# Combine weights of the expert stage: spreading products on TensorE replaced by transfers that repeat each row over the partitions

## The chip, the core and the metric

The kernel runs on one core of a Trainium2 chip, as a single launch. The metric is the device time of an execution in microseconds (us). The kernel before has a median of 749.16 us over three runs (748.51 to 760.14). A trace of one profiled execution says where its time goes.

## What is computed

The input is a batch of 2 sequences of 1024 tokens with 128 features, float32. Two layers follow each other. The first has causal attention with 16 heads over a latent of 32 and a feed-forward part with six small routed experts; the second has attention in windows of 64 tokens and then a mixture of experts, run twice. Only this last part is touched by the change:

```python
for _ in range(LOOPS):                       # 2
    zn = _rmsnorm(z, norm_w)
    x = zn.reshape(T, D)                     # 2048 tokens, 128 features
    combine = _combine_weights(x, w_macro, w_micro)      # [T, 8]
    h = jax.nn.silu(jnp.einsum('td,efd->tef', x, w1))    # 8 experts, 256 hidden
    y = jnp.einsum('tef,edf->ted', h, w2)
    mixed = jnp.einsum('ted,te->td', y, combine)
    z = z + mixed.reshape(B, S, D)
```

`combine` has a weight for every token and expert. It comes from softmaxes over four groups and the two experts of each, where the best two groups and the best expert in each are kept.

## The kernel before

Features lie on the 128 partitions and tokens along the free axis, in four chunks of 512 tokens. The program is written engine by engine: each engine has its own list of instructions in a fixed order, and semaphores hold an engine until another has done its part. Nothing is scheduled by a compiler, so an instruction that waits holds all that is behind it on its engine or queue.

The expert stage starts at about 520 us. It has 2 loops x 4 chunks x 8 experts = 64 units, numbered u; the pass q = u // 8 is one chunk in one loop and e = u % 8 is the expert. Products are done in float16 with the operands split into a high and a low half, three matmuls in place of one. A unit goes through these steps:

- `first_product(u)`, TensorE, L896 to L909: six matmuls of 512 columns into one of two halves of the PSUM tile stT. It runs three units ahead (AHEAD).
- `silu(u)`, ScalarE, L1196 to L1199: PSUM to the SBUF tile hid.
- `spread_weights(u)`, TensorE, L911 to L918: one matmul of a constant selection matrix (`spread`, 104 x 8 x 128, float16) with the weights `cT16` of the chunk. Its result in the PSUM bank bankY is row e of the combine weights, repeated on all 128 partitions. bankY is a single buffer: the next product waits until VectorE has used the last one (hid_w). It is issued two units ahead, after `first_product(u + 3)`.
- `weigh_hidden(u)`, VectorE, L1613 to L1618: hid times bankY, in place, 1024 columns. It waits for the silu and for the spreading product.
- `hidden_high(u)`, ScalarE, L1201 to L1204: the float16 high half into hidh. The low half is a subtraction, on VectorE for even u (`hidden_low`, L1620 to L1623) and on GpSimd for odd u (L521 to L524).
- `second_product(u)`, TensorE, L920 to L933: six matmuls that add up over the eight experts of a pass in one of two PSUM banks. After a pass, `add_mixed` on VectorE (L1575 to L1580) adds the sum to z.

The combine weights of a chunk are worked out on VectorE from small products of TensorE (`logits`, L872; `route` in five steps, L1535), in the layout tokens x experts. `turn_weights` (TensorE, L880 to L886) transposes them to 8 rows in the PSUM bank bankM. `weights_high` (ScalarE, L1165 to L1167) copies them to rows 0 to 7 of cT16 as float16, and `weights_low` (VectorE, L1508 to L1514) writes what is left over to rows 96 to 103. bankM is shared with the logits, a variance and the transposed output, so the next user waits until weights_low is done (semaphore c_lo). The weights of two chunks are ready ahead of the first unit; those of each further half (two chunks, 16 units) are made while the half before is worked on: TensorE and ScalarE do the turn and the move at steps 11 and 14 of it.

GpSimd builds the selection matrix at the start (L420, L429, L436) and zeroes cT16 at L496. SyncE (L346 to L392) issues all transfers: inputs, the placing of the first layer's queries into q_st (`place_queries`, L366 to L375, slices of 32 partitions to 32 partitions), the expert weights w1 and w2 (L387, L388), and at the end four stores of the output, each of which waits for its rows. Between 381 us and the first store it has nothing to do.

Of the kernel before, what the change touches and what calls it, by code (L numbers as in the profile page):

```python
# [11 lines left out]
F16 = mybir.dt.float16  # L12
# [103 lines left out]
def program(nc, a, out):  # L116
    with ExitStack() as ctx:
        def sb(name, shape, dt=F32):
            return ctx.enter_context(nc.sbuf_tensor(name, shape, dt))
# [55 lines left out]
        spread = sb("spread", [104, E1, P], F16)  # L175
# [3 lines left out]
        def sa(name, shape, dt=F32):  # L179
# [49 lines left out]
        kx = sb("kx", [P, 2, 2, NH, WIN])  # L229
        vw = sb("vw", [P, 2, 2, P])  # L230
        mx = sb("mx", [P, 2, NH])
        sub = sb("sub", [P, 2, NH, WIN])
        pw = sb("pw", [P, 2, NH, WIN])
        pT = sb("pT", [P, 2, NH // 2 * P])
        inv_w = sb("inv_w", [P, 2, P])
        w1 = sb("w1", [P, E1 * F1])
        w2 = sb("w2", [P, E1 * F1])
# [3 lines left out]
        cT16 = sb("cT16", [104, T], F16)  # L241
# [24 lines left out]
            "xn", "xn_hi", "xn_lo", "logits", "exp_in", "exp_out", "weights_ready", "cw_turned", "c_hi", "c_lo", "pre", "act",  # L266
            "hid_w", "hid_hi", "hid_lo_even", "hid_lo_odd", "y", "cb", "z")}
# [78 lines left out]
        def _(sp):  # L346
# [40 lines left out]
            sp.dma_start(w1[:], a["w1"]).then_inc(W["w12_loaded"], 16)  # L387
            sp.dma_start(w2[:], a["w2"]).then_inc(W["w12_loaded"], 16)  # L388
# [6 lines left out]
        def _(pool):  # L395
# [24 lines left out]
            pool.memset(spread[:], 0.0).then_inc(W["pchain"], 1)  # L420
# [3 lines left out]
            pool.wait_ge(W["pchain"], 5)  # L424
# [4 lines left out]
            pool.affine_select(out=spread[:], in_=spread[:], compare_op=ALU.not_equal, fill=1.0, base=0,  # L429
                               pattern=[[-1, E1], [0, P]], channel_multiplier=1).then_inc(W["pchain"], 1)  # L430
            pool.affine_select(out=ones_eo[:], in_=ones_eo[:], compare_op=ALU.is_ge, fill=0.0, base=0,
                               pattern=[[-WIN, 2], [0, HD1]], channel_multiplier=1).then_inc(W["pchain"], 1)
            pool.wait_ge(W["pchain"], 9)
            pool.affine_select(out=head_of[:], in_=head_of[:], compare_op=ALU.is_ge, fill=0.0, base=HD1 - 1,
                               pattern=[[HD1, NH]], channel_multiplier=-1).then_inc(W["pchain"], 1)
            pool.affine_select(out=spread[:], in_=spread[:], compare_op=ALU.not_equal, fill=1.0, base=-96,  # L436
                               pattern=[[-1, E1], [0, P]], channel_multiplier=1).then_inc(W["pchain"], 1)
# [58 lines left out]
            pool.memset(cT16[0:96, :], 0.0).then_inc(W["consts_b"], 1)  # L496
# [30 lines left out]
        def _(pe):  # L527
# [247 lines left out]
            pe.wait_ge(W["pchain"], 14)  # L775
# [81 lines left out]
            def var(k, c):  # L857
                pe.wait_ge(N["squared"], norm_count(k, "squared", c + 1))
                if k < 5:

                    pe.wait_ge(N["ln"], norm_count(k, "ln", c + 1) - 2)
                    to = quad[2 + c % 2]
                elif c % 2 == 0:
                    pe.wait_ge(E["c_lo"], NC + c)
                    to = bankM[:]
                else:

                    pe.wait_ge(E["z"], c + 1)
                    to = bank[1][:]
                mm(to, mean_w[:], sq[:, c * CH:(c + 1) * CH], start=True, stop=True).then_inc(N["var"], 1)  # L870

            def logits(k, h):  # L872
                pe.wait_ge(E["xn"], NC * k + 2 * h + 2)
                need(pe, E["c_lo"], NC * k + 2 * h)
                for i in range(NT // 2):
                    at = (NT // 2 * h + i) * P
                    m = mm(bankM[:, i * 12:(i + 1) * 12], xc[:, at:at + P], wrT[:], start=True, stop=True)
                m.then_inc(E["logits"], 1)

            def turn_weights(k, c):  # L880
                pe.wait_ge(E["weights_ready"], 2 * k + c // 2 + 1)
                if c % 2:
                    pe.wait_ge(E["c_lo"], NC * k + c)
                for i in range(4):
                    m = pe.transpose(bankM[0:E1, i * P:(i + 1) * P], wts[:, 4 * (c % 2) + i, :], identf[:])
                m.then_inc(E["cw_turned"], 1)  # L886
# [23 lines left out]

            def spread_weights(u):  # L911

                q, e = u // E1, u % E1
                cs = slice(q % NC * CH, (q % NC + 1) * CH)
                if e == 0:
                    pe.wait_ge(E["c_lo"], q + 1)
                need(pe, E["hid_w"], u)
                mm(bankY[:], spread[:, e, :], cT16[:, cs], start=True, stop=True).then_inc(E["cb"], 1)  # L918
# [35 lines left out]
            spread_weights(0)  # L954
            first_product(2)
            spread_weights(1)

            for u in range(UNITS):
                k, h, s = next_half(u)
                if s == 1 and k == 1:  # L960
                    var(5, 2 * h)
                    var(5, 2 * h + 1)
                if s == 4:
                    logits(k, h)
                if u + AHEAD < UNITS:
                    first_product(u + AHEAD)
                if u + 2 < UNITS:
                    spread_weights(u + 2)
                if s in (11, 14):
                    turn_weights(k, 2 * h + s // 14)  # L970
                if u in OUT_AT:
                    turn_out(OUT_AT.index(u))
                second_product(u)
# [3 lines left out]
        def _(act):  # L977
# [110 lines left out]
            for dst, src in ((w1h, w1), (w2h, w2)):  # L1088
                A(dst[:, 0, :], src[:], ACT.Copy, scale=UP).then_inc(W["w_hi"], 1)
# [75 lines left out]
            def weights_high(k, c):  # L1165
                act.wait_ge(E["cw_turned"], NC * k + c + 1)
                A(cT16[0:E1, c * CH:(c + 1) * CH], bankM[0:E1, :], ACT.Copy).then_inc(E["c_hi"], 1)  # L1167
# [25 lines left out]
            act.wait_ge(W["consts_b"], 2)  # L1193
            weights_high(0, 0)
            weights_high(0, 1)
# [10 lines left out]
            for u in range(UNITS + 2):  # L1206
# [13 lines left out]
                if s in (11, 14):  # L1220
                    weights_high(k, 2 * h + s // 14)
# [23 lines left out]
        def _(dve):  # L1245
# [179 lines left out]
            dve.wait_ge(W["pchain"], 14)  # L1425
# [25 lines left out]
            for n, (dst, src) in enumerate(((w1h, w1), (w2h, w2))):  # L1451
                dve.wait_ge(W["w_hi"], n + 1)
                V.scalar_tensor_tensor(out=dst[:, 1, :], in0=src[:], scalar=UP, in1=dst[:, 0, :],
                                       op0=ALU.mult, op1=ALU.subtract).then_inc(W["w_lo"], 1)
# [172 lines left out]
            for u in range(UNITS):  # L1627
# [12 lines left out]
                if s in (12, 15):  # L1640
                    weights_low(k, 2 * h + s // 15)
# [44 lines left out]
```

## Time and profile before

| What | us |
|---|---|
| Median of three runs | 749.16 |
| Lowest and highest run | 748.51, 760.14 |
| Profiled execution, its own time | 755.39 |
| Profiled execution, span from first to last instruction | 753.7 |
| TensorE busy in the span | 646.2 |
| VectorE busy | 452.7 |
| ScalarE busy | 458.2 |
| GpSimd busy | 353.5 |
| From the first matmul of first_product to the last start of weigh_hidden | 523.4 to 742.0 |

In the profile TensorE's matmuls are PE and its weight loads PEld, VectorE is DVE, ScalarE ACT, GpSimd POOL and SyncE SP; SPq is its queue of transfers. Line numbers are those of the kernel. A row gives the tile that is written, `<-`, and the tiles that are read. Matmul records overlap, since matmuls are pipelined. "Idle before" is the time in which the engine waited ahead of an instruction, with what ended the wait. PEclk is the granted TensorE clock as a share of 2.4 GHz, and the DMA share is the mean busy share of the core's sixteen transfer engines.

### The profile page before, as it was taken

The page shows a single profiled execution, that of the slowest core. Times are in us where ns is not written, and L with a number is a line of the kernel's source. Part 1 is how long each engine was busy: PE and PEld are TensorE (multiplying, and loading weights), DVE is VectorE, ACT ScalarE, POOL GpSimd, SP SyncE. Part 2 cuts the span into 40 slices and gives each one's busy share as a digit, 9 for nine tenths or more (in the row PEclk, how much of TensorE's full clock was granted, in tenths as well). Part 3 has the DMA queues.
Part 4 walks back from the last instruction along what each step waited for, and adds up shares of the span by engine and source line. Part 5 has one row for each costly group of instructions (what it writes and reads, how often), then busy time and mean ns, then how long its engine had stood idle before and what let it go on. Part 6 is the DMA issues. An engine that isn't in the chain of part 4 may idle for free.

```text
span 753.7 us, 11202 instructions
## 1 busy us (share of the span) xinstructions
PE 646.2 (86%) x4178; PEld 256.6 (34%) x4178; DVE 452.7 (60%) x540; ACT 458.2 (61%) x803; POOL 353.5 (47%) x358
## 2 busy tenths in 40 slices
PE   5997678889999999998887779986989798789996
PEld 4542122222222222222243335532434333343442
DVE  0547565666676667550055748875687477568674
ACT  1446365757576666668544636665775876775773
POOL 4017246777777776777810077500333233223343
PEclk9879599999999999999996979996999999999999
DMA  8011307000000000000020000000000000000000
GB/s 194 1 43 43 85 1 162 9 2 1 1 2 1 2 2 2 1 2 1 1 111 1 0 1 0 1 1 0 1 0 1 1 0 1 0 1 1 14 15 28
DMA packets 11969, 13.83 MB, mean 18 GB/s; under 512 B 3488, under 2 KB 8080, under 8 KB 11536
## 3 DMA queue, kind: packets, MB, share of 16 engines
q1 hardware_dynamic: 11920, 13.18, 7.2%
q8 instruction: 30, 0.49, 0.3%
q14 instruction: 19, 0.16, 0.1%
HBM read 5.77 MB, written 1.05 MB: 9 GB/s over the span
## 4 chain that ended last, share of the span: by engine, by line
PE 57%; DVE 19%; ACT 11%; issue 7%; POOL 4%; DMA 1%; SPq 0%; POOLq 0%; ACTq 0%; DVEq 0%
PE bankY L681 7%; PE stT L907 7%; PE bank L665 7%; PE bank L931 7%; ACT probs L1034 5%; DVE part_max L1332 5%; PE bankM L696 4%; DVE hid L1617 3%; PE stT L632 3%; PE stT L800 3%; PE stT L636 2%; DVE hidh L1622 2%; POOL hidh L523 2%; DVE row_max L1339 1%; PE bank L821 1%
## 5 line engine op out<-in xcount | busy, mean ns | idle before, releaser
L1332 DVE TENSOR_REDUCE part_max<-stT 128x4 f32<-128x2048 f32 (+2 forms) x80 | 147.8, 1864 | 84.1 <-PE stT L636 52.8
L523 POOL TENSOR_TENSOR hidh<-hid,hidh 128x1024 f16<-128x1024 f32 x32 | 76.0, 2376 | 184.0 <-ACT hidh L1204 184.0
L1034 ACT ACTIVATE probs<-bank 128x512 f32<-128x512 f32 (+2 forms) x256 | 112.1, 491 | 58.4 <-PE bank L665 55.2
L665 PE MATMUL bank<-q_st,lat 97*128 97x512 f16 (+3 forms) x384 | 106.0, 338 | 16.5 <-ACT probs L1034 7.9
L1617 DVE TENSOR_TENSOR hid<-bankY,hid 128x1024 f32<-128x1024 f32 x64 | 78.3, 1223 | 64.4 <-PE bankY L918 56.8
L931 PE MATMUL bank<-hidh,w2h 128*128 128x512 f16 x384 | 94.3, 382 | 19.2 <-DVE hidh L1622 10.5
L907 PE MATMUL stT<-xnh,w1h 128*128 128x512 f16 x384 | 95.1, 385 | 0.0
L1204 ACT ACTIVATE hidh<-hid 128x1024 f16<-128x1024 f32 x64 | 67.1, 1049 | 16.9 <-DVE hid L1617 16.6
L479 POOL TENSOR_TENSOR probs<-probs 128x768 f32<-128x768 f32 (+1 forms) x32 | 67.1, 2098 | 21.2 <-PE bankY L681 21.2
L1199 ACT ACTIVATE hid<-stT 128x1024 f32<-128x1024 f32 x64 | 65.0, 1016 | 17.8 <-PE stT L907 17.7
L665 PEld LDWEIGHTS bank<-q_st,lat 97*128 97x128 f16 x384 | 28.3, 97 | 120.4 <-ACT probs L1034 70.3
L479 POOL TENSOR_TENSOR hT<-hT,probs 128x1024 f32<-128x1024 f32 (+1 forms) x32 | 49.0, 1544 | 28.5 <-PE bankY L681 27.3
L681 PE MATMUL bankY<-probs,latO 128*32 128x512 f32 (+2 forms) x512 | 55.7, 507 | 5.2 <-POOL probs L466 5.1
L931 PEld LDWEIGHTS bank<-hidh,w2h 128*128 128x128 f16 x384 | 35.4, 98 | 69.9 <-DVE hidh L1622 18.7
L515 POOL TENSOR_TENSOR kx<-sq,head_of 128x512 f32<-128x512 f32 x32 | 34.0, 1084 | 49.7 <-ACT sq L1105 49.4
L907 PEld LDWEIGHTS stT<-xnh,w1h 128*128 128x128 f16 x384 | 38.1, 100 | 46.2 <-issue 3.2
L479 POOL TENSOR_TENSOR rstd<-rstd,probs 128x256 f32<-128x256 f32 (+1 forms) x32 | 40.3, 1270 | 12.8 <-PE bankY L681 11.6
L466 POOL TENSOR_SCALAR_AFFINE_SELECT probs<-probs 128x256 f32<-128x256 f32 x80 | 31.8, 413 | 26.3 <-ACT probs L1034 26.3
L1622 DVE TENSOR_TENSOR hidh<-hid,hidh 128x1024 f16<-128x1024 f32 x32 | 39.0, 1219 | 2.9 <-ACT hidh L1204 2.7
L1034 ACT ACTIVATE hT<-bank 128x512 f32<-128x512 f32 (+1 forms) x64 | 28.1, 494 | 20.0 <-PE bank L665 20.0
L1034 ACT ACTIVATE rstd<-bank 128x256 f32<-128x256 f32 (+1 forms) x64 | 28.2, 488 | 15.1 <-PE bank L665 14.5
L1327 DVE TENSOR_REDUCE part_max<-stT 128x8 f32<-128x2048 f32 x8 | 18.3, 2294 | 11.8 <-PE stT L636 11.8
(271 smaller groups left out, 950.9 us busy)
## 6 DMA issues: line engine op xcount, KB each, us to landing
q_st<-xc SPq DMA_DIRECT2D x8, 256.0 KB, 4.9
w<-in_w SPq DMA_DIRECT2D x2, 1024.0 KB, 5.9
x_rows<-in_x SPq DMA_DIRECT2D x4, 256.0 KB, 5.0
q_st<-q_hi SPq DMA_DIRECT2D x16, 64.0 KB, 2.0
q_st<-q_hi SPq DMA_DIRECT2D x8, 128.0 KB, 2.5
q_st<-sq SPq DMA_DIRECT2D x4, 256.0 KB, 5.2
out<-x_rows SPq DMA_DIRECT2D x4, 256.0 KB, 2.3
wmod<-in_wmod SPq DMA_DIRECT2D x2, 384.0 KB, 5.0
```

The source lines that it names most:

```text
L479: pool.tensor_tensor(a, a, b, ALU.add).then_inc(S["sums_ready"], 1)
L523: pool.tensor_tensor(hidh[:, u % HH, 1, :], hid[:, u % HB, :], hidh[:, u % HH, 0, :], ALU.subtract)\
L665: mm(bank[e % 2][:, 0:CH - q0], lat[0:97, bq * L + kb * P:bq * L + (kb + 1) * P], q_st[0:97, GR * g + j, c * CH + q0:(c + 1) * CH], start= ...
L681: m = mm(bankY[C0 * j:C0 * j + C0, q0:CH], latO[:, g // GR * QB + kb, :], probs_of(t)[:, j, 0:CH - q0], start=(kb == 0), stop=(kb == 4 * c ...
L907: m = mm(stT[:, u % 2, f * CH:(f + 1) * CH], w1h[:, wp, at:at + P], xnh[:, xp, cs], start=(t == 0), stop=(t == 2))
L931: m = mm(bank[q % 2][:], w2h[:, wp, at:at + P], hidh[:, u % HH, hp, f * CH:(f + 1) * CH], start=(e == 0 and n == 0), stop=(e == E1 - 1 and ...
L1034: A(probs_of(t)[:, j, 0:width], bank[e % 2][:, 0:width], ACT.Exp).then_inc(S["exp_done"], 1)
L1199: A(hid[:, u % HB, :], stT[:, u % 2, :], ACT.Silu, scale=1.0 / UP).then_inc(E["act"], 1)
L1204: A(hidh[:, u % HH, 0, :], hid[:, u % HB, :], ACT.Copy).then_inc(E["hid_hi"], 1)
L1332: last = V.tensor_reduce(part_max[:, :, u:u + 1], heads_max[:, :, at:at + width], AX.X, ALU.max)
L1617: V.tensor_tensor(h2, bankY[:].unsqueeze(1).broadcast_to([P, 2, CH]), h2, ALU.mult)\
L1622: V.tensor_tensor(hidh[:, u % HH, 1, :], hid[:, u % HB, :], hidh[:, u % HH, 0, :], ALU.subtract)\
```

## The change

The spreading product is left out, with its selection matrix and the split of the combine weights into halves. ScalarE now moves the turned weights from bankM to SBUF in float32 (`move_weights`, into rows 0 to 7 of the tile wxT, under the name cT32), and this move alone frees bankM (cw_moved in place of c_hi and c_lo). For each pass SyncE then issues eight transfers, one for each expert: row e of the chunk, 512 float32 in one partition, is read 128 times and written to the 128 partitions of a tile. The tiles for the repeated rows are two buffers of 8 x 512 float32 per partition: one takes the place of the float32 expert weights w1 and w2, which are used up by then, the other that of window tiles of the attention (kx, sub, pw), which become views of it. The transfers of pass q wait for the move of its weights and, from the third pass on, until all units of pass q - 2 are weighted. Each of the 16 buffer rows has its own semaphore. `weigh_hidden` waits for its row's transfer and multiplies hid by the row in SBUF. ScalarE's move in the second loop also waits until the old weights have been used.

The core of the diff (left out are the allocation and building of `spread`, the zeroing of cT16, the numbers of a counting semaphore that follow from it, and `[:]` behind names that have become views):

```diff
@@ -226,19 +225,21 @@
...
         qw = sb("qw", [P, 2, P])
-        kx = sb("kx", [P, 2, 2, NH, WIN])
+        cb1 = sb("cb1", [P, E1, CH])
+        kx = cb1[:, 0:4, :].rearrange("p (q w) (h k) -> p q w h k", q=2, h=NH)
         vw = sb("vw", [P, 2, 2, P])
         mx = sb("mx", [P, 2, NH])
-        sub = sb("sub", [P, 2, NH, WIN])
-        pw = sb("pw", [P, 2, NH, WIN])
+        sub = cb1[:, 4:6, :].rearrange("p q (h k) -> p q h k", h=NH)
+        pw = cb1[:, 6:8, :].rearrange("p q (h k) -> p q h k", h=NH)
         pT = sb("pT", [P, 2, NH // 2 * P])
         inv_w = sb("inv_w", [P, 2, P])
-        w1 = sb("w1", [P, E1 * F1])
-        w2 = sb("w2", [P, E1 * F1])
+        w12 = sb("w12", [P, 2, E1 * F1])
+        w1, w2 = w12[:, 0, :], w12[:, 1, :]
         w1h = sb("w1h", [P, 2, E1 * F1], F16)
...
         xnh = sb("xnh", [P, 2, T], F16)
-        cT16 = sb("cT16", [104, T], F16)
+        cT32 = wxT[0:E1, :]
+        cbw = [w12[:].rearrange("p n (a t) -> p (n a) t", t=CH), cb1[:]]
         hid = sb("hid", [P, HB, 2 * CH])
@@ -263,8 +264,9 @@
...
         E = {n: sem("e_" + n) for n in (
-            "xn", "xn_hi", "xn_lo", "logits", "exp_in", "exp_out", "weights_ready", "cw_turned", "c_hi", "c_lo", "pre", "act",
-            "hid_w", "hid_hi", "hid_lo_even", "hid_lo_odd", "y", "cb", "z")}
+            "xn", "xn_hi", "xn_lo", "logits", "exp_in", "exp_out", "weights_ready", "cw_turned", "cw_moved",
+            "pre", "act", "hid_w", "hid_hi", "hid_lo_even", "hid_lo_odd", "y", "z")}
+        cw_spread = [[sem(f"e_cw_spread{slot}_{e}") for e in range(E1)] for slot in range(2)]
         x_final = sem("x_final")
@@ -384,8 +386,16 @@
...
             sp.wait_ge(S["x_updated"], NG)
-            sp.dma_start(w1[:], a["w1"]).then_inc(W["w12_loaded"], 16)
-            sp.dma_start(w2[:], a["w2"]).then_inc(W["w12_loaded"], 16)
+            sp.dma_start(w1, a["w1"]).then_inc(W["w12_loaded"], 16)
+            sp.dma_start(w2, a["w2"]).then_inc(W["w12_loaded"], 16)
+            for q in range(2 * NC):
+                c = q % NC
+                sp.wait_ge(E["cw_moved"], q + 1)
+                if q >= 2:
+                    sp.wait_ge(E["hid_w"], E1 * (q - 1))
+                for e in range(E1):
+                    sp.dma_start(cbw[q % 2][:, e, :], cT32[e:e + 1, c * CH:(c + 1) * CH].unsqueeze(1).broadcast_to([1, P, CH]))\
+                        .then_inc(cw_spread[q % 2][e], 16)
             for c in range(NC):
@@ -861,7 +865,7 @@
...
                 elif c % 2 == 0:
-                    pe.wait_ge(E["c_lo"], NC + c)
+                    pe.wait_ge(E["cw_moved"], NC + c)
                     to = bankM[:]
@@ -871,7 +875,7 @@
...
                 pe.wait_ge(E["xn"], NC * k + 2 * h + 2)
-                need(pe, E["c_lo"], NC * k + 2 * h)
+                need(pe, E["cw_moved"], NC * k + 2 * h)
                 for i in range(NT // 2):
@@ -880,7 +884,7 @@
...
                 if c % 2:
-                    pe.wait_ge(E["c_lo"], NC * k + c)
+                    pe.wait_ge(E["cw_moved"], NC * k + c)
                 for i in range(4):
@@ -907,15 +911,6 @@
...
                 m.then_inc(E["pre"], 1)
-
-            def spread_weights(u):
-
-                q, e = u // E1, u % E1
-                cs = slice(q % NC * CH, (q % NC + 1) * CH)
-                if e == 0:
-                    pe.wait_ge(E["c_lo"], q + 1)
-                need(pe, E["hid_w"], u)
-                mm(bankY[:], spread[:, e, :], cT16[:, cs], start=True, stop=True).then_inc(E["cb"], 1)
@@ -951,9 +946,7 @@
...
             first_product(1)
-            spread_weights(0)
             first_product(2)
-            spread_weights(1)
@@ -964,8 +957,6 @@
...
                     first_product(u + AHEAD)
-                if u + 2 < UNITS:
-                    spread_weights(u + 2)
                 if s in (11, 14):
@@ -1162,9 +1153,11 @@
...
-            def weights_high(k, c):
+            def move_weights(k, c):
                 act.wait_ge(E["cw_turned"], NC * k + c + 1)
-                A(cT16[0:E1, c * CH:(c + 1) * CH], bankM[0:E1, :], ACT.Copy).then_inc(E["c_hi"], 1)
+                if k:
+                    act.wait_ge(E["hid_w"], E1 * (c + 1))
+                A(cT32[:, c * CH:(c + 1) * CH], bankM[0:E1, :], ACT.Copy).then_inc(E["cw_moved"], 1)
@@ -1190,9 +1183,8 @@
...
             inv_root(4, 3)
-            act.wait_ge(W["consts_b"], 2)
-            weights_high(0, 0)
-            weights_high(0, 1)
+            move_weights(0, 0)
+            move_weights(0, 1)
             def silu(u):
@@ -1218,7 +1210,7 @@
...
                 if s in (11, 14):
-                    weights_high(k, 2 * h + s // 14)
+                    move_weights(k, 2 * h + s // 14)
                 if u - AHEAD - 1 in OUT_AT:
@@ -1505,14 +1497,6 @@
...
-            def weights_low(k, c):
-                cs = slice(c * CH, (c + 1) * CH)
-                dve.wait_ge(E["c_hi"], NC * k + c + 1)
-                if k == 0 and c == 0:
-                    dve.wait_ge(W["consts_b"], 2)
-                V.tensor_tensor(cT16[96:104, cs], bankM[0:E1, :], cT16[0:E1, cs], ALU.subtract)\
-                    .then_inc(E["c_lo"], 1)
-
             def both(*ins):
@@ -1608,13 +1592,11 @@
...
             rms(0, 3)
-            weights_low(0, 0)
-            weights_low(0, 1)
             def weigh_hidden(u):
                 dve.wait_ge(E["act"], u + 1)
-                dve.wait_ge(E["cb"], u + 1)
+                dve.wait_ge(cw_spread[u // E1 % 2][u % E1], 16 * (u // (2 * E1) + 1))
                 h2 = hid[:, u % HB, :].rearrange("p (f t) -> p f t", f=2)
-                V.tensor_tensor(h2, bankY[:].unsqueeze(1).broadcast_to([P, 2, CH]), h2, ALU.mult)\
+                V.tensor_tensor(h2, cbw[u // E1 % 2][:, u % E1, :].unsqueeze(1).broadcast_to([P, 2, CH]), h2, ALU.mult)\
                     .then_inc(E["hid_w"], 1)
@@ -1637,8 +1619,6 @@
...
                     route(k, h, ROUTE_AT.index(s))
-                if s in (12, 15):
-                    weights_low(k, 2 * h + s // 15)
                 if u in OUT_AT:
```

## Rows read from the trace of the kernel before

**Rows 1.** The page: busy time by engine, and the chain that ended last by engine.

```profile
PE 646.2 (86%) x4178; PEld 256.6 (34%) x4178; DVE 452.7 (60%) x540; ACT 458.2 (61%) x803; POOL 353.5 (47%) x358
...
PE 57%; DVE 19%; ACT 11%; issue 7%; POOL 4%; DMA 1%; SPq 0%; POOLq 0%; ACTq 0%; DVEq 0%
```

**Rows 2.** Busy time in stretches of the expert stage (with PEclk, DMA share, GB/s).

```profile
523.40:742.50 219.10, 197.73 (x910) 88.10 (x909) 149.33 (x212) 156.68 (x169) 73.92 (x31) 0.99 0.01 4
720.00:740.00 20.00, 20.00 (x96) 9.19 (x95) 14.27 (x13) 14.84 (x16) 7.04 (x4) 1.00 0.05 14
```

**Rows 3.** Waits from 520 us on: us in total, times, longest us.

```profile
DVE hid L1617 <- PE bankY L918: 56.8, 40, 3.5
...
PEld bank L931 <- DVE hidh L1622: 18.7, 21, 1.8
...
ACT hidh L1204 <- DVE hid L1617: 16.6, 27, 1.2
PEld bank L931 <- POOL hidh L523: 13.7, 12, 2.3
```

**Rows 4.** The spreading product's line, L918: duration ns min/median/max, starts.

```profile
L918 PE MATMUL bankY<-cT,spread x64: 381/381/634, 527.2 to 741.5; 104*128 104x512 f16 x64
```

**Rows 5.** The weighting on VectorE, L1617: duration, starts.

```profile
L1617 DVE TENSOR_TENSOR hid<-bankY,hid x64: 1216/1225/1225, 527.6 to 742.0; 128x1024 f32<-128x1024 f32 x64
```

**Rows 6.** Timeline, begin of the expert stage: start us, us, instruction, idle before.

```profile
521.13 0.59 ACT L1167 ACTIVATE cT<-bankM 8x512 f16<-8x512 f32 x1 [1.57 <-PE bankM L885]
521.75 0.68 DVE L1513 TENSOR_TENSOR cT<-bankM,cT 8x512 f16<-8x512 f32 x1 [1.12 <-ACT cT L1167]
...
522.58 1.01 PE L885 MATMUL bankM<-identf,wts 128*8 128x128 f32 x4 [1.54 <-DVE cT L1513]
...
527.16 0.38 PE L918 MATMUL bankY<-cT,spread 104*128 104x512 f16 x1
...
527.65 1.23 DVE L1617 TENSOR_TENSOR hid<-bankY,hid 128x1024 f32<-128x1024 f32 x1 [2.71 <-PE bankY L918]
```

**Rows 7.** Timeline, end of the kernel.

```profile
742.03 1.23 DVE L1617 TENSOR_TENSOR hid<-bankY,hid 128x1024 f32<-128x1024 f32 x1 [0.55 <-PE bankY L918]
...
750.96 0.37 SPq L391 DMA_DIRECT2D out<-x_rows  x1
```

**Rows 8.** The page's DMA issues: count, KB each, us from issue to landing.

```profile
q_st<-xc SPq DMA_DIRECT2D x8, 256.0 KB, 4.9
w<-in_w SPq DMA_DIRECT2D x2, 1024.0 KB, 5.9
...
q_st<-neg_max SPq DMA_DIRECT2D x8, 8.0 KB, 1.8
```

**Rows 9.** Two stretches with full DMA queues: columns as in rows 2.

```profile
384.00:387.50 3.50, 3.50 (x9) 1.48 (x9) 0.71 (x2) 2.88 (x5) 0.00 (x0) 1.00 0.99 419
117.00:132.00 15.00, 13.97 (x110) 3.45 (x108) 8.03 (x6) 8.19 (x21) 8.85 (x16) 0.91 0.96 198
```

**Rows 10.** SyncE's queue in the second of these stretches.

```profile
115.38 0.60 SPq L374 DMA_DIRECT2D q_st<-xc  x1
...
120.29 2.71 SPq L374 DMA_DIRECT2D q_st<-xc  x2
```

**Rows 11.** Timeline: GpSimd's share of the low halves, alone and beside VectorE.

```profile
531.90 2.13 POOL L523 TENSOR_TENSOR hidh<-hid,hidh 128x1024 f16<-128x1024 f32 x1 [45.37 <-ACT hidh L1204]
...
556.75 1.22 DVE L1622 TENSOR_TENSOR hidh<-hid,hidh 128x1024 f16<-128x1024 f32 x1
556.80 3.16 POOL L523 TENSOR_TENSOR hidh<-hid,hidh 128x1024 f16<-128x1024 f32 x1 [3.23 <-ACT hidh L1204]
```

**Rows 12.** Timeline: GpSimd's constants at the start.

```profile
4.89 0.95 POOL L420 MEMSET spread<- 104x1024 f16 x1
...
21.17 0.41 POOL L444 COPY wv_eo<-wqkv 128x64 f32<-128x64 f32 x2 [11.87 <-DMA rb<-in_rb]
```

More of the change, by code:

```diff
@@ L174, in program @@
         wrT = sb("wrT", [P, NGR + E1])
-        spread = sb("spread", [104, E1, P], F16)
         attn = ExitStack()
@@ L419, in _ @@
             pool.memset(head_of[:], 1.0).then_inc(W["pchain"], 1)
-            pool.memset(spread[:], 0.0).then_inc(W["pchain"], 1)
             pool.memset(wv_eo[:], 0.0).then_inc(W["pchain"], 1)
             pool.memset(ones_eo[:], 1.0).then_inc(W["pchain"], 1)
-            pool.wait_ge(W["pchain"], 5)
+            pool.wait_ge(W["pchain"], 4)
             pool.affine_select(out=earlier[:], in_=earlier[:], compare_op=ALU.is_ge, fill=0.0, base=-1,
@@ L428, in _ @@
                                pattern=[[-HD1, NH]], channel_multiplier=1).then_inc(W["pchain"], 1)
-            pool.affine_select(out=spread[:], in_=spread[:], compare_op=ALU.not_equal, fill=1.0, base=0,
-                               pattern=[[-1, E1], [0, P]], channel_multiplier=1).then_inc(W["pchain"], 1)
             pool.affine_select(out=ones_eo[:], in_=ones_eo[:], compare_op=ALU.is_ge, fill=0.0, base=0,
                                pattern=[[-WIN, 2], [0, HD1]], channel_multiplier=1).then_inc(W["pchain"], 1)
-            pool.wait_ge(W["pchain"], 9)
+            pool.wait_ge(W["pchain"], 7)
             pool.affine_select(out=head_of[:], in_=head_of[:], compare_op=ALU.is_ge, fill=0.0, base=HD1 - 1,
                                pattern=[[HD1, NH]], channel_multiplier=-1).then_inc(W["pchain"], 1)
-            pool.affine_select(out=spread[:], in_=spread[:], compare_op=ALU.not_equal, fill=1.0, base=-96,
-                               pattern=[[-1, E1], [0, P]], channel_multiplier=1).then_inc(W["pchain"], 1)
             pool.affine_select(out=ones_eo[:], in_=ones_eo[:], compare_op=ALU.is_ge, fill=0.0, base=WIN - 1,
@@ L495, in _ @@
             pool.memset(wx[:, :, 0:R0], 1.0).then_inc(W["consts_b"], 1)
-            pool.memset(cT16[0:96, :], 0.0).then_inc(W["consts_b"], 1)
             pool.wait_ge(N["h"], norm_count(2, "h", h2_count))
@@ L774, in _ @@
             norm(2, lambda e, c: e.wait_ge(W["x_ffn"], c + 1), True)
-            pe.wait_ge(W["pchain"], 14)
+            pe.wait_ge(W["pchain"], 11)
             mm(bank[0][:, 2 * P:2 * P + 1], owT[:], bqkv[:, 2:3], start=True, stop=True)\
@@ L1088, in _ @@
             for dst, src in ((w1h, w1), (w2h, w2)):
-                A(dst[:, 0, :], src[:], ACT.Copy, scale=UP).then_inc(W["w_hi"], 1)
+                A(dst[:, 0, :], src, ACT.Copy, scale=UP).then_inc(W["w_hi"], 1)
             for c in range(NC):
@@ L1424, in _ @@
             dve.wait_ge(W["exp_out"], 1)
-            dve.wait_ge(W["pchain"], 14)
+            dve.wait_ge(W["pchain"], 11)
             softmax_out(pr[:, :, 0:E0].unsqueeze(2), 1)
@@ L1452, in _ @@
                 dve.wait_ge(W["w_hi"], n + 1)
-                V.scalar_tensor_tensor(out=dst[:, 1, :], in0=src[:], scalar=UP, in1=dst[:, 0, :],
+                V.scalar_tensor_tensor(out=dst[:, 1, :], in0=src, scalar=UP, in1=dst[:, 0, :],
                                        op0=ALU.mult, op1=ALU.subtract).then_inc(W["w_lo"], 1)
```

## The prediction

> **What bounds the kernel now.** I read the page first: TensorE is busy 86% of the span and carries 57% of the chain that ended last, VectorE 19% [rows 1]. That mixes stages, so the next view is the busy time of the expert stage alone, from the first expert product at 523.4 us to the last weighting at 742.5 us. TensorE is busy 197.73 of 219.10 us there, ScalarE 156.68, VectorE 149.33, GpSimd 73.92, and the transfers do almost nothing, a share of 0.01. In one of its last stretches TensorE is full: 96 matmuls in 20.00 us, 0.208 us for each [rows 2]. So a matmul costs 0.21 us of TensorE's time there, although its own record is 0.381 us long, since neighbours overlap [rows 4]. The third view is who waited for whom: VectorE waited 56.8 us for the spreading product, and TensorE waited for the low halves from VectorE (18.7 us) and from GpSimd (13.7 us) [rows 3]. The stage is bound by TensorE's work plus these stalls. The transfers are idle, and it is to them that the change gives work.
>
> **What is taken away.** There are 64 spreading products [rows 4] of 0.208 us: 64 x 0.208 = 13.3 us of TensorE's time, on the path wherever TensorE is full. With them goes VectorE's wait on them (56.8 us), most of which is slack: without it the weighting waits for the next thing, which is the silu on ScalarE or the landing of a transfer. The eight subtractions for the low half of the weights go (0.68 us each on VectorE, 5.5 us together), beside TensorE's work but for the first pair, behind which the second turn of the weights waits [rows 6]: 0.7 us earlier, and what is then late is the weighting. GpSimd loses its three instructions on the spread matrix at the start and the zeroing of the halves; it then stands idle 11.87 us until a load, so these cost and give nothing [rows 12].
>
> **What is added.** Each of eight chunk passes now issues eight transfers on SyncE, 64 in all. Each reads 512 float32 of one partition (2 KB) 128 times and writes 256 KB. The price of such a transfer decides everything, and no row shows one with a single source partition. The rows bound it:
> - Low end: weights from HBM over all 128 partitions run at 419 GB/s with the transfer engines 0.99 busy [rows 9]. 262 KB at that rate is 0.63 us.
> - The nearest in kind: the query placements, also 256 KB, SBUF to SBUF in 2 KB pieces, but from 32 partitions to 32 partitions. They run at 198 GB/s with the engines 0.96 busy [rows 9], that is 1.32 us each.
> - High end: if rate goes with the number of partitions read, one gets 198/32 = 6.2 GB/s, 42 us each.
>
> The pair of rows 9 is what I build on. The sixteen engines are as busy in one stretch as in the other and move less than half as much, so in the query placements they stand waiting for the memory's side. 419/16 = 26.2 GB/s is one engine's share; 198 GB/s is the share of 7.6 engines. I read this as 32 partitions lying behind about eight paths, each as wide as one engine. One partition then lies behind one path, and the sixteen engines queue at it: 262 KB / 26.2 GB/s = 10.0 us for a transfer. That is an estimate. It lies far nearer to the 32-partition row divided by eight paths (10.6 us) than to either end, and I take 10.0.
>
> The Trainium skill has the same reading with a figure: SBUF — State Buffer, section "Door 1: The DMA port swizzle", says that four neighbouring partitions share one of sixteen ports and measured 27.6 GB/s through one, 189 through the eight of 32 partitions. The 198 GB/s of this trace agrees with the second; no run shows the first. By it a transfer takes 9.5 us and the sum below comes to about 1140 us.
>
> **The sum.** A unit of the stage (one expert on one chunk) takes 219.10/64 = 3.42 us now [rows 2]. A transfer of 10.0 us per unit can't hide under 3.4 us: the two buffers of eight rows allow a head start but no faster rate. The stage becomes a stream of 64 transfers:
> - The first weights are in SBUF at 521.13 + 0.59 = 521.7 us [rows 6]; this doesn't move, except that nothing on VectorE follows.
> - Issue to landing without the data: a transfer of 8 KB landed 1.8 us after its issue [rows 8].
> - 64 x 10.0 = 640 us. Last landing: 521.7 + 1.8 + 640 = 1163.5.
> - From the start of the last weighting to the end: the span of 753.7 less 742.03 [rows 5, 7] is 11.7 us. I add 2 us in case TensorE is granted 1.2 GHz in place of 2.4 there, as it was for a part of the second stretch of rows 9 (a mean of 0.91 against 1.00 in the first). Span 1177.
> - The profiled execution's time was 755.39 for its span of 753.7, 1.7 more: 1179. It lies 6.2 us above the median of the runs (749.16), so 1173 on the median's scale. I say 1172.
>
> Are there holes in the stream, or is work beside it longer? The other work of a unit (twelve matmuls, 2.5 us even at full clock or 5 at half; silu and high half on ScalarE; 1.22 us of weighting [rows 5]) all fits in 10 us. Transfers of pass q wait for the weights of q (moved by ScalarE) and for the weighting of the whole pass q-2. In each half of sixteen units the next half's weights are routed in units 5 to 10 and moved once ScalarE has handled units 11 and 14. The last three rows or more of the pass before are then still to come, about 30 us, so the next pass's transfers stand in the queue in time. SyncE issues one in 0.60 us while there is room and is held at the transfers' pace when there is none, 2.71 us for two [rows 10]; here it will be held some 10 us for each. Behind it on that queue stand only the four output stores; three of them will be late and hidden, and the last comes after everything as now [rows 7]. ScalarE's move of the weights now also waits for the weightings of pass c, long done. TensorE's turn and logits wait for ScalarE's move in place of VectorE's subtraction, earlier than before.
>
> **The weighting itself.** Its factor came from PSUM and now comes from SBUF, at 1.22 us before [rows 5]; I take it unchanged. But it now has both inputs in SBUF, as the low half on VectorE has. Beside such an instruction GpSimd's low half took 3.16 us, against 2.13 us alone [rows 11]. At 10 us per unit this costs nothing; with hidden transfers it can cost up to two times 1.03 us in each of GpSimd's 32 instructions, 66 us, and at least nothing. The Trainium skill states it as a rule (SBUF — State Buffer, "Who interferes with whom": a VectorE instruction with two SBUF inputs contends with a GpSimd instruction that reads SBUF), which this row bears out.
>
> **The rivals.**
> - *The transfers are hidden.* If reads of one row aren't limited by the row (only the writes were, in rows 9), a transfer takes 0.63 to 1.32 us, below the 3.42 us of a unit, and the first lands before 527.65 us, when weighting begins today [rows 6]. Then 13.3 us of TensorE's work go, and some 5 us of its stalls: 749.2 - 18 = 731 us. For it: idle transfers, 2 KB pieces. Against it: the half rate of rows 9 has to come from somewhere, and nothing says that it is the writing side alone. Chance 0.14. Within it GpSimd's longer low halves decide: TensorE waits for them 13.7 us today [rows 3], and if each of the 32 grew by 1.03 us with no slack, 33 us would come on top and make 764; half of that, and the gain is gone.
> - *Several paths at once.* Rows 0 to 3 and 4 to 7 may lie behind different paths, with engines that run ahead into the next transfers using both: 5 us each, 320 us, end at about 853. For it: nearly four query placements were in flight at once (4.9 us to landing [rows 8] at 1.32 us each). Against it: all sixteen engines take the transfers in one order. Chance 0.08.
> - *A row is slower than a path.* 128 reads of the same 2 KB may get less than an engine's width, 13 to 42 us each: 1365 us and up, 1813 at 20 us. Chance 0.08.
>
> **How the numbers follow.** One path, 9.4 to 13 us a transfer, has the remaining 0.70; its own range is 1134 to 1365, its value 1172. With the two-path case the range 850 to 1365 holds 0.78 and a little of the slower case's edge: I write 850 to 1370. Faster by over 2% (about what a measurement of this kernel can tell from no change) needs hidden transfers and no loss to GpSimd: 0.08. Within 2%: 0.05. Slower: 0.87, the three slow cases and a hundredth of the hidden one.
>
> **What the changed profile would show.** Right: the expert stage grows to some 650 us with the transfer engines near fully busy and about 26 GB/s moved; VectorE's idle time before the weighting goes from TensorE to the transfers into the combine rows, some 7 us per unit; SyncE's queue is held; issue to landing is tens of us once the queue is full; TensorE is busy a quarter of the stage. Wrong: a transfer rate near 200 GB/s or above in that stage, transfers landing within 3 us of issue, and TensorE still full with 12 matmuls a unit; then the time is 731, or GpSimd's low halves at 3.2 us or more are what TensorE waits for.

## The result and the profile after

The changed kernel takes 1075.38 us (median of four runs, 1072.24 to 1076.6) against 752.93 us for the kernel before in the same comparison: a ratio of 1.429, 95% interval 1.422 to 1.437. It is slower by some 322 us. The forecast was slower, 1172 us with a range of 850 to 1370; sign and mechanism came out as forecast, the size was too large by 97 us.

The page of the changed kernel, with the chain that ended last and the issues of transfers:

```profile
PE 701.0 (65%) x4114; PEld 268.2 (25%) x4114; DVE 446.2 (42%) x532; ACT 457.0 (43%) x803; POOL 348.1 (33%) x354
...
SPq 48%; PE 28%; DVE 8%; ACT 7%; issue 4%; DMA 3%; POOL 2%; ACTq 0%; POOLq 0%; DVEq 0%
...
w<-wxT SPq DMA_DIRECT2D x32, 256.0 KB, 27.6
cb<-wxT SPq DMA_DIRECT2D x32, 256.0 KB, 27.6
```

TensorE led the chain with 57% before [rows 1]; now SyncE's queue does with 48%. Each of the 64 transfers lands 27.6 us after its issue in the median, against 4.9 us for the query placements of the same size [rows 8]. The expert stage, from the first weighting to the last, in the columns of rows 2:

```profile
525.00:1057.00 532.00, 250.75 (x824) 100.34 (x824) 143.06 (x204) 151.98 (x165) 73.10 (x31) 0.71 0.88 32
```

Counted from the first product on, as in rows 2, the stage grew from 219 to 543 us (514.4 to 1057.2). The transfer engines are 0.88 busy and move 32 GB/s; the query placements moved 198 GB/s at 0.96 [rows 9]. TensorE is busy under half of the time, and its mean granted clock is 0.71 of 2.4 GHz, so a part of the time it has 1.2; it was 0.99 before [rows 2]. Its longer busy time in this stage goes with the lower clock, and it costs nothing, since what is waited for is the transfers.

Who waited for whom from 520 us on (us in total, times, longest):

```profile
DVE hid L1599 <- DMA w<-wxT: 212.8, 31, 13.0
DVE hid L1599 <- DMA cb<-wxT: 184.9, 32, 8.6
```

Those are 397.7 us over 63 of the 64 weightings, where VectorE waited 56.8 us for the spreading product [rows 3]. The next rows are four neighbouring weightings of the second pass (experts 1 to 4) in the timeline:

```profile
609.60 1.23 DVE L1599 TENSOR_TENSOR hid<-cb,hid 128x1024 f32<-128x1024 f32 x1 [7.39 <-DMA cb<-wxT]
...
619.21 1.23 DVE L1599 TENSOR_TENSOR hid<-cb,hid 128x1024 f32<-128x1024 f32 x1 [6.05 <-DMA cb<-wxT]
...
623.98 1.23 DVE L1599 TENSOR_TENSOR hid<-cb,hid 128x1024 f32<-128x1024 f32 x1 [1.31 <-DMA cb<-wxT]
...
633.73 1.23 DVE L1599 TENSOR_TENSOR hid<-cb,hid 128x1024 f32<-128x1024 f32 x1 [6.30 <-DMA cb<-wxT]
```

Three things stand there. The weighting itself takes 1.23 us, as before [rows 5]. The usual distance is 9.6 to 9.8 us: 262,144 bytes in 9.61 us are 27.3 GB/s. And the row of expert 3 comes 4.77 us after that of expert 2. From then on this repeats in every pass: rows 3 and 7 come some 3 to 5 us after the row ahead of them, the others after 9.4 to 10.1 us. Expert 0 of the second pass is weighted at 599.94 us and that of the fourth at 733.02 us: 66.5 us a pass, 8.3 us a transfer. Where row 3 comes early, the rate of the transfers rises as well (two stretches, columns as above):

```profile
616.00:624.00 8.00, 4.72 (x18) 1.78 (x16) 3.41 (x11) 1.97 (x2) 0.00 (x0) 0.90 0.66 49
624.00:632.00 8.00, 4.51 (x12) 1.53 (x12) 3.29 (x7) 1.97 (x2) 3.03 (x1) 0.57 0.92 28
```

While row 3 ends and row 4 begins, 49 GB/s are moved, and 28 GB/s behind it. That pattern, which no row of the kernel before could show, is what the first two experiments take up.

The first transfer's issue and the last weighting:

```profile
513.45 17.66 SPq L397 DMA_DIRECT2D w<-wxT  x4
...
525.41 1.22 DVE L1599 TENSOR_TENSOR hid<-w,hid 128x1024 f32<-128x1024 f32 x1 [13.02 <-DMA w<-wxT]
...
1057.24 1.23 DVE L1599 TENSOR_TENSOR hid<-cb,hid 128x1024 f32<-128x1024 f32 x1 [3.61 <-DMA cb<-wxT]
```

The first weighting comes 12.0 us after the first issue (1.8 and 10.0 were forecast), and from the last weighting to the end of the span of 1070.5 us it is 13.3 us (13.7 forecast).

### The profile page after: what moved, and what is told of

Read it like the earlier page. It is cut to its first block, busy times and chain, and to the rows that moved or that the text cites. A ratio compares the mean times of both kernels' runs of the same rounds, so it can differ in the third digit from the quotient of the medians.

```text
span 1070.5 us, 11125 instructions
## 1 busy us (share of the span) xinstructions
PE 701.0 (65%) x4114; PEld 268.2 (25%) x4114; DVE 446.2 (42%) x532; ACT 457.0 (43%) x803; POOL 348.1 (33%) x354
## 4 chain that ended last, share of the span: by engine, by line
SPq 48%; PE 28%; DVE 8%; ACT 7%; issue 4%; DMA 3%; POOL 2%; ACTq 0%; POOLq 0%; DVEq 0%
SPq L397 48%; PE bankY L685 5%; PE bank L669 5%; ACT probs L1025 4%; DVE part_max L1324 4%; DMA cb<-wxT 3%; PE bankM L700 3%; PE stT L636 2%; PE stT L804 2%; PE stT L640 2%; DVE row_max L1331 1%; PE bank L825 1%; PE stT L555 1%; PE stT L817 1%; PE bank L810 1%
## 5 line engine op out<-in xcount | busy, mean ns | idle before, releaser
L926 PE MATMUL bank<-hidh,w2h 128*128 128x512 f16 x384 | 136.7, 513 | 221.6 <-DVE hidh L1604 215.9
L1599 DVE TENSOR_TENSOR hid<-w,hid 128x1024 f32<-128x1024 f32 x32 | 41.5, 1297 | 215.3 <-DMA w<-wxT 212.8
L911 PE MATMUL stT<-xnh,w1h 128*128 128x512 f16 x384 | 119.5, 461 | 0.0
L926 PEld LDWEIGHTS bank<-hidh,w2h 128*128 128x128 f16 x384 | 44.0, 122 | 299.3 <-DVE hidh L1604 229.6
L1599 DVE TENSOR_TENSOR hid<-cb,hid 128x1024 f32<-128x1024 f32 x32 | 39.2, 1225 | 184.9 <-DMA cb<-wxT 184.9
L911 PEld LDWEIGHTS stT<-xnh,w1h 128*128 128x128 f16 x384 | 45.9, 120 | 71.2 <-issue 46.1
L519 POOL TENSOR_TENSOR cb<-sq,head_of 128x512 f32<-128x512 f32 x32 | 34.0, 1086 | 50.6 <-ACT sq L1096 49.6
## 6 DMA issues: line engine op xcount, KB each, us to landing
w<-wxT SPq DMA_DIRECT2D x32, 256.0 KB, 27.6
cb<-wxT SPq DMA_DIRECT2D x32, 256.0 KB, 27.6
```

The lines of the kernel that those rows point to most:

```text
L911: m = mm(stT[:, u % 2, f * CH:(f + 1) * CH], w1h[:, wp, at:at + P], xnh[:, xp, cs], start=(t == 0), stop=(t == 2))
L926: m = mm(bank[q % 2][:], w2h[:, wp, at:at + P], hidh[:, u % HH, hp, f * CH:(f + 1) * CH], start=(e == 0 and n == 0), stop=(e == E1 - 1 and ...
L1599: V.tensor_tensor(h2, cbw[u // E1 % 2][:, u % E1, :].unsqueeze(1).broadcast_to([P, 2, CH]), h2, ALU.mult)\
```

## The experiments

Two questions were open after the result. Is the price of a transfer set by the one partition that is read, and by which width of path? And what would the change be worth with transfers that are hidden, where the forecast had put 731 us?

**Order of the rows alone.**

```diff
-                for e in range(E1):
+                for e in (0, 4, 1, 5, 2, 6, 3, 7):
```

> Only the order in which SyncE issues the eight transfers of a pass is changed: rows 0, 4, 1, 5, 2, 6, 3, 7 in place of 0 to 7. Theory A (rows 0 to 3 lie behind one path, rows 4 to 7 behind another, each of about 27 GB/s): with the change as it is, a pass takes 66.7 us and its fourth and eighth row come some 4 us after the third and seventh, where the others come every 9.6 us. Alternating keeps both paths at work, so a pass takes 8 x 9.6 / 2 = 38.6 us and the run about 1075 - 8 x 28 = 850 us. Rival B (a path for each single row, or one queue that takes one transfer after the other at a fixed price): the order changes nothing, 1075 us. Rival C (any two neighbours on different rows overlap): nothing either.

It took 901.94 us, a ratio of 1.195 (1.183 to 1.207) to the kernel before. SyncE's queue, start and duration of the issues of whole passes:

```profile
613.21 36.57 SPq L397 DMA_DIRECT2D w<-wxT  x8
649.88 38.62 SPq L397 DMA_DIRECT2D cb<-wxT  x8
704.57 16.80 SPq L397 DMA_DIRECT2D w<-wxT  x4
```

A pass is issued in 36.6 to 38.6 us, where theory A gave 38.6 and the change as it is needs 66.5. With nothing but the order changed, rivals B and C fall: rows 0 to 3 share something that rows 4 to 7 don't, and two rows on different sides of that border move at the same time. The run missed 850 us by a hole that A didn't reckon with: after every second pass SyncE waits for ScalarE's move of the next weights. From 688.50 (649.88 + 38.62) to 704.57 that is 16.1 us. Three such holes are 48 us, and 902 less 48 is 854.

**Rows four partitions apart.** The weights are turned into partitions 0, 4, ... 28.

```diff
-        cT32 = wxT[0:E1, :]
+        cT32 = wxT[0:4 * E1, :]
+        wts4 = sb("wts4", [P, NT // 2, 4 * E1])
...
-                    sp.dma_start(cbw[q % 2][:, e, :], cT32[e:e + 1, c * CH:(c + 1) * CH]...
+                    sp.dma_start(cbw[q % 2][:, e, :], cT32[4 * e:4 * e + 1, c * CH:(c + 1) * CH]...
...
```

> The eight rows of combine weights are turned into partitions 0, 4, 8 to 28 in place of 0 to 7 (the weights are written to a tile of 32 columns with zeros between); the transfers are the same, one for each row. Theory A (four neighbouring partitions share a path): eight paths are used, and as the sixteen engines spread over the transfers in the queue, a transfer takes between 1.3 us (all eight at once, as in the query placements at 198 GB/s) and 4.8 us (two at a time, as at the borders between rows 3 and 4 now). Under 3.4 us it is hidden and the run is near 740 us; at 4.8 us it is about 840 us. Rival B (a price for each transfer or row, wherever it lies): 1075 us.

838.3 us, a ratio of 1.111 (1.102 to 1.120). Its stage:

```profile
540.00:810.00 270.00, 197.61 (x794) 82.91 (x793) 149.15 (x198) 142.97 (x156) 69.61 (x30) 0.89 0.88 57
```

57 GB/s is twice 27.3 and a little more: two rows at a time, 4.6 us a transfer, though all eight rows lie apart. The end of theory A's range with two at a time came out (840 us). Rows 0 to 3 and 4 to 7 come one behind the other within their group and overlap across its border, and rows four partitions apart overlap each time: so four neighbouring partitions share a path, and a path is about 27 GB/s wide. The rate is that of two paths, not of eight. What holds it at two isn't settled; no run here separates the transfers' order on each engine from the depth of the queue.

**Half the bytes.** The rows are moved and repeated as float16.

```diff
-        cT32 = wxT[0:E1, :]
-        cbw = [w12[:].rearrange("p n (a t) -> p (n a) t", t=CH), cb1[:]]
+        cT32 = sb("cT32", [E1, T], F16)
+        cbh = sb("cbh", [P, 2, E1, CH], F16)
+        cbw = [cbh[:, 0], cbh[:, 1]]
```

> The change with the combine weights moved and repeated as float16: 1 KB pieces, 128 KB a transfer, the same 64 transfers of 128 pieces from one partition each, and nothing else (the lower half of the weights' digits is left out). Theory A (the path from the partition has a width in bytes): a transfer takes half, 4.8 us, and the pass 33 us, so 1075 - 8 x 33 = 810 us or a little more. Rival B' (a price for each piece, whatever its size): 1075 us.

803.27 us in one run, beside 750.26 us for the kernel before, near the 810 us expected. The stage moves the same 32 to 33 GB/s with half the bytes, so the price goes with bytes and not with pieces:

```profile
540.00:780.00 240.00, 185.14 (x800) 79.82 (x798) 149.90 (x197) 142.48 (x157) 70.73 (x29) 0.94 0.81 33
```

**Rows read from HBM.** SyncE stores a pass's eight rows to HBM and repeats them from there.

```diff
+                sp.dma_start(cw_dram[q], cT32[:, c * CH:(c + 1) * CH]).then_inc(cw_stored, 16)
+                sp.wait_ge(cw_stored, 16 * (q + 1))
                 for e in range(E1):
-                    sp.dma_start(cbw[q % 2][:, e, :], cT32[e:e + 1, ...
+                    sp.dma_start(cbw[q % 2][:, e, :], cw_dram[q, e].partition_broadcast(P))\
```

> SyncE first stores the eight rows of a pass to HBM (16 KB), waits for that, and then the eight transfers read each row 128 times from HBM in place of SBUF. Theory A (the limit is the one SBUF partition that is read): the limit is gone, a transfer takes about 1 us, it is hidden, and the run is near 740 us with some 4 us more at the first unit. Rival D (the limit is the writing of 128 partitions in 2 KB pieces, or the repeated reading of one address wherever it lies): a transfer still takes near 9 us, and the run stays near 1075 us.

758.07 us, a ratio of 1.009 (1.005 to 1.013). The transfers are hidden: VectorE waits for one of them, the first, 5.8 us. The same writes of 2 KB pieces to 128 partitions are hidden here, so rival D falls and the limit of the changed kernel is the SBUF side that is read. But 740 us didn't come. The weightings, their group by source buffer, and GpSimd's low halves (busy us, mean ns, idle before):

```profile
L531 POOL TENSOR_TENSOR hidh<-hid,hidh 128x1024 f16<-128x1024 f32 x32 | 80.9, 2530 | 182.8 <-ACT hidh L1200 182.8
...
L1603 DVE TENSOR_TENSOR hid<-cb,hid 128x1024 f32<-128x1024 f32 x32 | 60.8, 1903 | 4.7 <-ACT hid L1195 2.4 <-issue 2.2
L1603 DVE TENSOR_TENSOR hid<-w,hid 128x1024 f32<-128x1024 f32 x32 | 52.2, 1640 | 37.4 <-ACT hid L1195 31.6 <-DMA w<-cw_dram 5.8
```

The 64 weightings take 113.0 us (60.8 and 52.2), 34.7 us more than the 78.3 us that they took in the kernel before, at 1.22 us each [rows 5]. GpSimd's 32 take 80.9 us, against 76.0 us before.

**One transfer only**, so that the transfers cost nothing but the first landing.

```diff
-            for q in range(2 * NC):
+            for q in range(1):
...
-                for e in range(E1):
+                for e in range(1):
...
-                V.tensor_tensor(h2, cbw[u // E1 % 2][:, u % E1, :]...
+                V.tensor_tensor(h2, cbw[0][:, 0, :]...
```

> Only the first of the 64 transfers is issued, and every unit is weighted by its row, so 63 transfers are left out and the weights of the other experts and chunks with them; all else is as in the change. It measures what the change is worth with transfers that cost nothing. Theory A (TensorE's work sets the stage): 13.3 us of matmuls and some 5 us of stalls go and the first weighting is some 6 us late, 735 to 745 us against 753 us. Rival E (the weighting with both inputs in SBUF makes GpSimd's low halves late): GpSimd's instructions take 3.2 us or more in place of 2.1 to 2.4 us, TensorE waits for them more than the 13.7 us of before, and the run is 750 to 765 us.

764.36 us, a ratio of 1.012 (1.004 to 1.020): no gain without transfers either. The timeline shows one place where two engines hold each other up; the runs behind this one test whether that is the cause:

```profile
557.77 1.22 DVE L1602 TENSOR_TENSOR hidh<-hid,hidh 128x1024 f16<-128x1024 f32 x1
...
558.21 2.76 POOL L525 TENSOR_TENSOR hidh<-hid,hidh 128x1024 f16<-128x1024 f32 x1 [3.01 <-ACT hidh L1194]
558.90 3.15 DVE L1597 TENSOR_TENSOR hid<-w,hid 128x1024 f32<-128x1024 f32 x1
```

Read by their ends, the three run one after the other. VectorE's low half ends at 558.99. GpSimd's, begun in the meantime, ends 1.98 us after that, at 560.97, about its length of 2.13 us alone. The weighting, begun at 558.90, ends 1.08 us after GpSimd, at 562.05, about its own 1.23 us. So its 3.15 us are a wait of two thirds, which the profile shows as work. In rows 11 it was GpSimd that began second and lost 1.03 us. Rival E came out in its time and had the pair right, but not who loses: GpSimd's 32 instructions grow little, from 76.0 to 80.0 us together, and the 64 weightings from 78.3 to 112.3 us. TensorE waits 23.6 us for GpSimd's low halves, against 13.7 us before.

**GpSimd's low halves cut to 8 columns**, in that kernel and in the kernel before.

```diff
-                pool.tensor_tensor(hidh[:, u % HH, 1, :], hid[:, u % HB, :], hidh[:, u % HH, 0, :], ALU.subtract)\
+                pool.tensor_tensor(hidh[:, u % HH, 1, 0:8], hid[:, u % HB, 0:8], hidh[:, u % HH, 0, 0:8], ALU.subtract)\
```

> As the run with a single transfer (764.36 us), with GpSimd's odd low halves cut to 8 of 1024 columns; the rest of them is left out. Theory E: without a long GpSimd instruction beside it the weighting takes 1.22 us in every unit, and the run falls by 25 us or more, to 740 us or less. Rival (the run is held by something else, such as the first transfer or the silu): it falls only by what the same cut gives in the kernel before.

> The kernel before with the same cut of GpSimd's odd low halves to 8 columns, the rest left out. TensorE waited 13.7 us for them, so at most that and some is gained: 735 to 750 us. Against the run with a single transfer and the same cut it says what the spreading products cost where GpSimd is out of the way: by theory A the other is some 13 to 18 us faster, less the 6 us by which its first transfer is late.

With one transfer 748.79 us, a ratio of 0.993 (0.989 to 0.997), all weightings at 1.22 us in the mean; the kernel before with the cut 752.23 us, 0.999 (0.995 to 1.004). The cut is worth 1.9 points of ratio in the one (1.012 to 0.993) and nothing measurable in the other, so some 14 us of the run with one transfer were the two engines holding each other up. Both runs stayed above what was expected (740 us or less, and 735 to 750 us). Against the cut kernel before, the spreading products' removal gives 3.4 us, where 7 to 12 us were expected; the two intervals touch, so the size is uncertain. The first weighting comes 10.3 us after the first product, 4.7 us in the other, so without the late first landing it would be about 9 us by this estimate, less than the 13.3 us of matmuls. Where the rest went isn't shown.

**All low halves on VectorE**, with the rows from HBM: GpSimd's loop is removed and `hidden_low(u)` is called for every unit.

```diff
...
-                if u % 2 == 0:
-                    hidden_low(u)
+                hidden_low(u)
```

> As the run that reads the rows from HBM (758.07 us, transfers hidden), with GpSimd's 32 low halves moved to VectorE, so that no GpSimd instruction runs beside the weighting. Theory E (a VectorE instruction with two SBUF inputs and a GpSimd instruction that reads SBUF hold each other up): all 64 weightings take 1.22 us, where they took 1.64 to 1.90 us in the mean and up to 3.15 us. VectorE then has 64 x 1.22 + 64 x 1.22 = 156 us of weighting and low halves, against 113.0 + 38.9 = 151.9 us now, so the time stays about the same, 745 to 765 us. Rival F (the long weightings come from the transfers that write SBUF at the same time): weightings of over 2 us remain where transfers run.

739.9 us, a ratio of 0.985 (0.978 to 0.991): faster than both kernels, and better than was expected.

```profile
L1604 DVE TENSOR_TENSOR hidh<-hid,hidh 128x1024 f16<-128x1024 f32 x64 | 78.2, 1222 | 16.8 <-ACT hidh L1196 16.5
L1599 DVE TENSOR_TENSOR hid<-cb,hid 128x1024 f32<-128x1024 f32 x32 | 39.1, 1221 | 4.9 <-ACT hid L1191 4.9
L1599 DVE TENSOR_TENSOR hid<-w,hid 128x1024 f32<-128x1024 f32 x32 | 39.0, 1222 | 13.3 <-ACT hid L1191 7.4 <-DMA w<-cw_dram 6.0
```

All 64 weightings take 1.22 us with the transfers running, so rival F falls. VectorE's sum hardly changes (156.3 us against 151.9), as expected, but an odd unit's low half now takes 1.22 us where GpSimd took 2.53. TensorE's weight loads wait 32.8 us for low halves in all, where they waited 48.3 us in the run before this change (26.1 for GpSimd's, 22.2 for VectorE's). Leaving GpSimd's low halves out gave the kernel before nothing measurable, so the gain over that kernel can hardly come from the move alone; the kernel before with all low halves on VectorE was not run.

**The silu kept in PSUM**, with the rows from HBM and GpSimd's low halves as they were.

```diff
-                need(pe, E["act"], u - 1)
+                need(pe, E["hid_w"], u - 1)
...
-                A(hid[:, u % HB, :], stT[:, u % 2, :], ACT.Silu, scale=1.0 / UP)...
+                A(stT[:, u % 2, :], stT[:, u % 2, :], ACT.Silu, scale=1.0 / UP)...
...
+                a2 = stT[:, u % 2, :].rearrange("p (f t) -> p f t", f=2)
...
```

> As the run that reads the rows from HBM (758.07 us), but the silu writes back to its PSUM tile and the weighting reads that tile in place of the SBUF tile, so that only one of its inputs is in SBUF; the next first product into that half of the tile waits for the weighting. Theory E: the weightings take 1.22 us again, GpSimd's low halves are as in the kernel before, and the 13.3 us of TensorE's spreading products are gained at last: 730 to 745 us. Rival: the PSUM tile is held longer, TensorE waits for the weighting, and the run is 750 us or more with weightings of 1.22 us.

746.42 us, a ratio of 0.993 (0.988 to 0.997), just above the 730 to 745 us expected. Half of the weightings:

```profile
L1605 DVE TENSOR_TENSOR hid<-w,stT 128x1024 f32<-128x1024 f32 x32 | 39.0, 1220 | 50.7 <-ACT stT L1194 50.7
```

One input in PSUM, the other in SBUF, GpSimd at work beside it: 1.22 us, and no weighting of the 64 takes longer. So the weighting's stall needs both inputs in SBUF. TensorE's weight loads now wait 20.2 us for GpSimd's low halves, against 13.7 us in the kernel before.

**GpSimd's low halves split** between GpSimd and VectorE in that kernel, 512 columns each.

```diff
...
-                pool.tensor_tensor(hidh[:, u % HH, 1, :], hid[:, u % HB, :], hidh[:, u % HH, 0, :], ALU.subtract)\
+                pool.tensor_tensor(hidh[:, u % HH, 1, CH:], hid[:, u % HB, CH:], hidh[:, u % HH, 0, CH:], ALU.subtract)\
...
+                n = CH if u % 2 else 2 * CH
-                V.tensor_tensor(hidh[:, u % HH, 1, :], hid[:, u % HB, :], hidh[:, u % HH, 0, :], ALU.subtract)\
+                V.tensor_tensor(hidh[:, u % HH, 1, 0:n], hid[:, u % HB, 0:n], hidh[:, u % HH, 0, 0:n], ALU.subtract)\
...
-                if u % 2 == 0:
-                    hidden_low(u)
+                hidden_low(u)
```

> The run with the rows from HBM and the silu in PSUM (746.42 us), with GpSimd's low halves split: it does 512 of 1024 columns of the odd ones, VectorE the other 512 beside it. TensorE waited some 20 us for GpSimd's low halves in that run; a GpSimd instruction of half the length should take 1.1 us in place of 2.13 us. If these waits hold the stage, 735 to 742 us, as fast as or faster than with all low halves on VectorE (739.9 us). If VectorE's half is as late as GpSimd's whole was, 745 us.

742.04 us, a ratio of 0.987 (0.983 to 0.991). A GpSimd instruction takes 1.16 us in the median, as expected, and the time is at the upper end of the 735 to 742 us expected; it can't be told from that of the run with all low halves on VectorE.

## Why the prediction was right, and where it was off

- *TensorE's removal is no matter once the transfers are late:* right. SyncE's queue leads the chain.
- *A transfer costs 10.0 us, one path of 26.2 GB/s:* right in mechanism, mis-sized. Within a group of four rows it is 9.6 us. The mean over 63 distances is (1057.24 - 525.41)/63 = 8.44 us, because at two borders in each pass two paths work at once. The second rival, several paths at once, had this as a separate case with all rows overlapping, at about 853 us and a chance of 0.08; in truth it happens at the borders only. Its counter-argument, that all engines take the transfers in one order, didn't keep the rows at a border apart. The sum: 63 x (10.0 - 8.44) = 98 us too much. So 1075 us lies below the range of the one-path case alone (1134 to 1365) and above the two-path case; the range as written holds it because it spans both.
- *The stream starts at 521.7 us:* it started at 513.45. The stages ahead of it vary by that much: the first product of the kernels measured here starts between 514 and 524 us, the kernel before with the cut included. That is 8 us of the gap; 98 and 8 are the 106 us between the forecast span of 1177 and the 1070.5 us measured. On the scale of the medians the gap is 97 us: the prediction took off 6 us, by which the profiled execution before lay above the median, and the one after lies 3 us below it.
- *No holes in the stream:* right for the change as it is; SyncE never waited for the weights after the first pass. At a faster rate they appear, three of 16 us in the run with alternating rows.
- *TensorE is busy a quarter of the stage:* it was 47% (250.75 of 532 us). The quarter took the matmuls at the full clock, 0.208 us each; the mean granted clock was 0.71.
- *By the Trainium skill's figure (SBUF — State Buffer, "Door 1: The DMA port swizzle", 27.6 GB/s for four neighbouring partitions) 9.5 us:* the trace now agrees, with 27.3 GB/s while rows of one group of four are read.
- *The rival with hidden transfers, 731 us:* its price was wrong. With hidden transfers the run takes 758 us. That lies within the 731 to 764 us that the prediction gave for it with GpSimd's losses counted, but not for that reason. The step that failed: the prediction left the weighting at 1.22 us and let only GpSimd's low halves grow. In that run a weighting loses up to 1.9 us to GpSimd, 34.7 us over the 64, and GpSimd's 32 low halves grow by 4.9 us together. The prediction drew on the Trainium skill (SBUF — State Buffer, "Who interferes with whom") and priced only one side. That section of the Trainium skill says that issue order decides which of the two blocks. The timeline with one transfer agrees with it for both: GpSimd waits behind VectorE's low half, and the weighting behind GpSimd.

## What to carry to other kernels

Before a transfer is priced by its bytes, count the groups of four partitions that it reads: here repeating one SBUF row over 128 partitions ran at 27 GB/s, transfers from 32 partitions to 32 at 198 GB/s [rows 9], and the same repetition from HBM was hidden. When an operand moves from PSUM to SBUF, look at who else reads SBUF at that time: beside GpSimd's low half a weighting of 1.22 us took up to 3.15 us. And price the case in which the transfers are hidden with all that the change does to the engines, not just with what it takes away.

## What was not expected of the hardware

Two transfers from different groups of four partitions overlap, but with rows from eight groups, one after the other in the queue, the rate stayed at 57 GB/s, two groups' worth. And a weighting that waits for GpSimd's reads is shown as busy, 3.15 us of which some 1.9 us are a wait: in the run with rows from HBM VectorE's weightings show 113.0 us busy where 78.3 us did the same work before.
